# Attention weights kept as single fp32 tiles, their products with the values in two column halves of TensorE's array

### What is the reference?

```python
qkv = hidden_states @ w_attn + b_attn
q, k, v = jnp.split(qkv, 3, axis=-1)          # each reshaped to (B, S, 32, 32)
scores = jnp.einsum('bqhd,bkhd->bhqk', q, k) * SCALE
...
scores = jnp.where(causal[None, None], scores + bias[None], -jnp.inf)
attn = jax.nn.softmax(scores, axis=-1)
out = jnp.einsum('bhqk,bkhd->bqhd', attn, v).reshape(B, S, HIDDEN)
return out @ w_proj + b_proj
```

### Which lines change?

The weights stay in one fp32 tile per slot (20 buffers of pt); the second exponential, the rest and their buffers are gone, and so are GpSimd's part and the low half of the values in the QKV phase (33 values per key and head are stored instead of 98). All 40 products of a head are fp32 with 33 stationary columns. Those of even key tiles write partitions 0 to 32 of p_o, those of odd ones partitions 64 to 96; they are issued four slots at a time, after every fourth slot, even and odd in turn. The four masked products of the last query group begin with a product of zeros for the odd half. ScalarE copies the two halves out with two instructions, TensorE turns 97 rows instead of 65, and VectorE adds the two halves.

```diff
@@ class HeadPlan
-    LAG = 6
-    SOON = 1
-    RAW = 10
-    RING = 9
-    LOWS = 9
+    LAG = 4
+    BATCH = 4
+    PIECE = 512
+    RAW = 20
     HALVES = 2
...
+    def batch(self, s):
+
+        return self.LAG + self.BATCH - 1 if (s + 1) % self.BATCH == 0 else None
@@ phase_qkv, scalar
-                        act.activation(v_out[k % 2][:, :, :, 1:1 + HD].rearrange("p a t d -> p t a d"), turned, ACT.Copy).then_inc(v_high, 1)
-                        act.activation(wide(v_out[k % 2][:, :, :, VS + 1:VC]).rearrange("p a t d -> p t a d"), turned, ACT.Copy
-                                       ).then_inc(v_full, 1)
+                        act.activation(v_out[k % 2][:, :, :, 1:VC].rearrange("p a t d -> p t a d"), turned, ACT.Copy).then_inc(v_full, 1)
@@ phase_attention, gpsimd
+            for k in range(2):
+                step.link(pool.memset(ot[k][:], 0.0))
+            step.link(pool.memset(none[:], 0.0))
...
-                pool.tensor_tensor(pt_l[plan.ring(s, plan.LOWS)][:, c:], pt[s % plan.RAW][:, c:], wide(pt_h[r][:, c:]),
-                                   ALU.subtract).then_inc(low_p, 1)
@@ phase_attention, vector
-                got = p_s[buf][:, 0:QG * OC].rearrange("p (q c) -> p q c", q=QG)
+                got = p_s[buf][:, 0:QG * OC].rearrange("p (q a d) -> p q d a", q=QG, a=2)[:, :, 0:VC, :]
                 dve.wait_ge(item_done, n + 1)
-                dve.reciprocal(share[:], got[:, :, 0]).then_inc(osum_made, 1)
-                dve.tensor_reduce(osum[:], got[:, :, 1:VS].rearrange("p q (a d) -> p q d a", a=2), AX_X, ALU.add).then_inc(item_used, 1)
+                dve.tensor_reduce(osum[:], got, AX_X, ALU.add).then_inc(item_used, 1)
...
-                dve.tensor_tensor(pt_l[plan.ring(s, plan.LOWS)][:, c:], pt[s % plan.RAW][:, c:], wide(pt_h[r][:, c:]), ALU.subtract).then_inc(low_d, 1)
@@ phase_attention, scalar
                 act.activation(pt[s % plan.RAW][:, c:], p_t[s % 2][:, c:], ACT.Exp).then_inc(exp_done, 1)
-                if plan.split[s]:
-                    r = plan.ring(s)
-                    before = plan.ring_before(h, s)
-                    after(act, pv_done, N * before[0] + before[1] + 1)
-                    act.activation(pt_h[r][:, c:], p_t[s % 2][:, c:], ACT.Exp).then_inc(high_made, 1)
...
-                act.activation(ot[u % 2][:], p_o[u % 2][0:VS, :], ACT.Copy).then_inc(ot_copied, 1)
+                for at in (0, ODD):
+                    act.activation(ot[u % 2][at:at + VC, :], p_o[u % 2][at:at + VC, :], ACT.Copy).then_inc(ot_copied, 1)
@@ phase_attention, tensor
                 before = back(h, s, 2, N)
                 if exists(before[0]):
-                    scores_read(pe, *before)
+                    after(pe, exp_done, N * before[0] + before[1] + 1)
...
-            def weigh(h, b, s):
+            def weigh(h, b, at):
...
-                if plan.split[s]:
-                    r = plan.ring(s)
-                    high_ready(pe, h, s)
-                    pe.matmul(p_o[u % 2][0:VS, c:], vs[b][:, k, 0:VS], pt_h[r][:, c:], start=first, stop=False)
-                    low_ready(pe, h, s)
-                    last = pe.matmul(p_o[u % 2][0:VS, c:], vs[b][:, k, 0:VS], pt_l[plan.ring(s, plan.LOWS)][:, c:], start=False, stop=final)
-                else:
-                    after(pe, exp_done, N * h + s + 1)
-                    last = pe.matmul(p_o[u % 2][0:1 + HD, c:], wide(vs[b][:, k, VS:VC]), pt[s % plan.RAW][:, c:], start=False, stop=final)
-                last.then_inc(pv_done, 1)
+                after(pe, exp_done, N * h + at + plan.BATCH)
+                for e in range(at, at + plan.BATCH, 2):
+                    if plan.slots[e][2] == 0 and g == 0:
+                        pe.matmul(p_o[u % 2][ODD:ODD + VC, 0:P], vs[b][:, 0, :], none[:], start=True, stop=False)
+                    for p0 in range(0, HALF, plan.PIECE):
+                        for s in (e, e + 1):
+                            k = plan.slots[s][2]
+                            c = masked_columns(g, k)
+                            lo, hi = max(p0, c), p0 + plan.PIECE
+                            if lo >= hi:
+                                continue
+                            first = k < 2 and lo == c and not (g == 0 and k == 1)
+                            to = ODD * (k % 2)
+                            last = pe.matmul(p_o[u % 2][to:to + VC, lo:hi], vs[b][:, k, :], pt[s % plan.RAW][:, lo:hi], start=first,
+                                             stop=(k >= QG * g + QG - 2 and hi == HALF))
+                            if hi == HALF:
+                                last.then_inc(pv_done, 1)
```

More of the change, by code:

```diff
@@ L27 @@
 HD = D // H
-VS = 2 * HD + 1
-VC = VS + HD + 1
+VC = HD + 1
+ODD = 64
 QG = 4
@@ L370, in phase_qkv @@
         y_l = [sb(f"y_l{k}", [P, HALF], F32R) for k in range(NB)]
-        v_out = [sb(f"v_out{k}", [P, P // HD, TB, VC], F32R) for k in range(2)]
+        v_out = [sb(f"v_out{k}", [P, P // HD, TB, VC]) for k in range(2)]
         rows_raw = sb("rows_raw", [P, HALF])
@@ L391, in phase_qkv @@
         v_ones = sem("v_ones")
-        v_high = sem("v_high")
-        v_ready = sem("v_ready")
         v_full = sem("v_full")
@@ L430, in store @@
                     else:
-                        sp.wait_ge(v_ready, NB * i + k + 1)
+                        sp.wait_ge(v_ones, 2)
                         sp.wait_ge(v_full, NB * i + k + 1)
                         sp.dma_start(a["v_dram"][bass.ds(P // HD * i, P // HD), :, TB * k:TB * k + TB, :].rearrange("a p t d -> p a (t d)"),
-                                     wide(v_out[k % 2][:]).rearrange("p a t d -> p a (t d)")).then_inc(v_stored[k % 2], 16)
+                                     v_out[k % 2][:].rearrange("p a t d -> p a (t d)")).then_inc(v_stored[k % 2], 16)
             staggered(sp, KT, lambda i, b: None, store)
@@ L479, in _ @@
             for k in range(2):
-                for one in (0, VS):
-                    dve.memset(wide(v_out[k][:, :, :, one:one + 1]), 1.0).then_inc(v_ones, 1)
-            dve.wait_ge(v_ones, 4)
+                dve.memset(v_out[k][:, :, :, 0:1], 1.0).then_inc(v_ones, 1)
             dve.wait_ge(rows_in, 32)
@@ L486, in _ @@
             dve.wait_ge(bias_in, 16)
[L488 to L494, removed]
             def weights(i, b):
@@ L515, in results @@
                         dve.tensor_tensor(y_l[k][:], y[k % 2][:], wide(y_h[k][:]), ALU.subtract).then_inc(y_split, 1)
[L516 to L519, removed]
             staggered(dve, KT, weights, results)
@@ L525, in turn_v @@
                 pe.wait_ge(y_biased, NB * (3 * i + 2) + k + 1)
-                after(pe, v_ready, NB * i + k - 1)
                 after(pe, v_full, NB * i + k - 1)
@@ L582, in __init__ @@
         assert max(t for t, _ in self.items) < n
-        self.split = [i not in (1, 12, 19, 26) for i in range(n)]
-        assert sum(self.split) % self.RING == 0 and sum(self.split) % self.LOWS == 0
-        self.low = [None if not x else "P" if i in (3, 8, 11, 14, 18, 23, 24, 27, 29, 31, 32, 33, 37) else "D" for i, x in enumerate(self.split)]
+        assert n % self.BATCH == 0 and self.LAG % self.BATCH == 0 and self.BATCH % 2 == 0
+        assert all((x + 1) % self.BATCH == 0 for x in self.ends)
+    def batch(self, s):
+        return self.LAG + self.BATCH - 1 if (s + 1) % self.BATCH == 0 else None
     def pieces(self, u):
@@ L595, in width @@
         return P * (QG * self.groups[x[1]] + x[2] + 1)
[L597 to L605, removed]
     def present(self, h):
@@ L654, in phase_attention @@
     NI = len(plan.items)
-    NS = sum(plan.split)
     assert NI % 2 == 0 and N % plan.RAW == 0 and N % 2 == 0 and NG % 2 == 0 and len(plan.ahead) % 2 == 0
@@ L659, in phase_attention @@
     KR = ROWS + 4
-    OC = 80
+    OC = P
+    OR = ODD + VC
     HQ = NT // 2
@@ L670, in phase_attention @@
         ks = [sb(f"ks{b}", [P, T], F32R) for b in range(3)]
-        vs = [sb(f"vs{b}", [P, NT, VC], F32R) for b in range(3)]
+        vs = [sb(f"vs{b}", [P, NT, VC]) for b in range(3)]
         top = sb("top", [P, NT, 2])
@@ L676, in phase_attention @@
         pt = [sb(f"pt{k}", [P, HALF]) for k in range(plan.RAW)]
-        pt_h = [sb(f"pt_h{k}", [P, HALF], F32R) for k in range(plan.RING)]
-        pt_l = [sb(f"pt_l{k}", [P, HALF], F32R) for k in range(plan.LOWS)]
-        ot = [sb(f"ot{k}", [VS, HALF]) for k in range(2)]
+        none = sb("none", [P, P])
+        ot = [sb(f"ot{k}", [OR, HALF]) for k in range(2)]
         share = sb("share", [P, QG])
-        osum = sb("osum", [P, QG, HD])
+        osum = sb("osum", [P, QG, VC])
         p_s = [ps(f"p_s{k}", [P, CHUNK]) for k in range(2)]
@@ L700, in phase_attention @@
         exp_done = sem("exp_done")
-        high_made = sem("high_made")
-        low_p = sem("low_p")
-        low_d = sem("low_d")
         pv_done = sem("pv_done")
@@ L713, in heads @@
                 body(h, h % 3)
[L715 to L722, removed]
-            if plan.split[s]:
```

(83 more changed lines are left out.)

### Where does the old version spend its time?

How to read it: one execution, slowest core, us unless ns; L and a number is a source line. 1 busy time by engine, 2 the same in 40 slices (tenths; PEclk the granted TensorE clock), 3 DMA queues, 4 the chain that set the end, 5 groups by cost and what they waited for, 6 DMA issues and landing times. The chain is left out here.

```text
span 2579.7 us, 36280 instructions
## 1 busy us (share of the span) xinstructions
PE 2422.9 (94%) x11776; PEld 1699.6 (66%) x11776; DVE 1671.8 (65%) x2946; ACT 1353.1 (52%) x2944; POOL 666.9 (26%) x593
## 2 busy tenths in 40 slices
PE   6789999999959999999999999999999989988999
PEld 5677777787725556555565556555565558867887
DVE  6833222222248888898988888898988843445444
ACT  2211111111118888888888888888888851011000
POOL 5300000000003333334343333334343332221111
PEclk9999999999959999999999999999999989989999
DMA  5543333333362223131313223131313021121001
GB/s 163 172 136 124 124 127 112 109 127 111 108 151 51 56 59 69 46 76 39 76 40 75 55 60 68 47 76 39 76 39 76 2 98 41 49 86 46 33 33 41
DMA packets 70140, 200.83 MB, mean 78 GB/s; under 512 B 10460, under 2 KB 27868, under 8 KB 63708
## 3 DMA queue, kind: packets, MB, share of 16 engines
q1 hardware_dynamic: 62952, 174.90, 24.2%
q0 software_dynamic: 7040, 24.12, 3.1%
HBM read 122.15 MB, written 76.32 MB: 77 GB/s over the span
## 5 line engine op out<-in xcount | busy, mean ns | idle before, releaser
L812 DVE TENSOR_REDUCE top<-p_s 128x1 f32<-128x1024 f32 (+7 forms) x768 | 692.7, 911 | 147.2 <-PE p_s L981 81.5
L922 ACT ACTIVATE pt<-p_t 128x512 f32<-128x512 f32 (+3 forms) x1280 | 692.3, 541 | 169.0 <-PE p_t L1028 83.5
L792 POOL TENSOR_TENSOR pt_l<-pt,pt_h 128x512 fp32r<-128x512 f32 (+3 forms) x416 | 494.1, 1197 | 875.1 <-ACT pt_h L927 824.9
L927 ACT ACTIVATE pt_h<-p_t 128x512 fp32r<-128x512 f32 (+3 forms) x1152 | 625.7, 543 | 0.0
L1025 PE MATMUL p_t<-qs,ks 100*128 100x512 f32 (+3 forms) x1280 | 545.9, 427 | 24.6 <-ACT pt_h L927 23.4
L872 DVE TENSOR_TENSOR pt_l<-pt,pt_h 128x512 fp32r<-128x512 f32 (+3 forms) x736 | 454.4, 628 | 16.9 <-ACT pt_h L927 14.7
L1045 PE MATMUL p_o<-pt_h,vs 128*65 128x512 f32 (+3 forms) x1152 | 428.8, 372 | 0.0
L978 PE MATMUL p_s<-ks,qs 100*128 100x512 f32 (+3 forms) x1280 | 400.0, 385 | 30.2 <-DMA qs<-rows_scratch 24.4
L1047 PE MATMUL p_o<-pt_l,vs 128*65 128x512 f32 (+3 forms) x1152 | 414.0, 360 | 0.0
L1025 PEld LDWEIGHTS p_t<-qs,ks 100*128 100x128 f32 x1280 | 247.4, 193 | 174.8 <-ACT pt_h L927 116.1
L99 PE MATMUL p_y<-xh,wq_h 128*128 128x512 f32 x768 | 307.3, 400 | 28.5 <-DVE y L511 18.6
(11 more groups left out here) (158 smaller groups left out, 3018.5 us busy)
## 6 DMA issues: line engine op xcount, KB each, us to landing
v_scratch<-v_out SPq DMA_DIRECT2D x32, 784.0 KB, 3.6
vs<-v_scratch SPq DMA_DIRECT2D x32, 784.0 KB
qs<-qh_scratch SPq DMA_DIRECT2D x64, 256.0 KB
ks<-kh_scratch SPq DMA_DIRECT2D x64, 256.0 KB
wq_raw<-in_w_qkv POOLq DMA_DIRECT2D x24, 512.0 KB, 4.3
h_scratch<-w_row SPq DMA_DIRECT2D x16, 512.0 KB, 3.9
qh_scratch<-y_h SPq DMA_DIRECT2D x32, 256.0 KB, 2.8
ql_scratch<-y_l SPq DMA_DIRECT2D x32, 256.0 KB, 3.3
```

The source lines that it names most:

```text
L792: pool.tensor_tensor(pt_l[plan.ring(s, plan.LOWS)][:, c:], pt[s % plan.RAW][:, c:], wide(pt_h[r][:, c:]), ALU.subtract).then_inc(low_p, 1)
L812: dve.tensor_reduce(top[:, t, c // CHUNK:c // CHUNK + 1], p_s[buf][:, 0:width], AX_X, ALU.max).then_inc(item_used, 1)
L922: act.activation(pt[s % plan.RAW][:, c:], p_t[s % 2][:, c:], ACT.Exp).then_inc(exp_done, 1)
L927: act.activation(pt_h[r][:, c:], p_t[s % 2][:, c:], ACT.Exp).then_inc(high_made, 1)
```

### How fast was the old version?

| | before |
| --- | --- |
| time, median of 2 runs | 2587.19 us (2582.6 to 2591.78) |
| profiled execution | 2581.38 us, span 2579.7 us |
| TensorE matmul (PE) busy | 2422.9 us, 94% |
| VectorE (DVE) busy | 1671.8 us, 65% |
| ScalarE (ACT) busy | 1353.1 us, 52% |
| GpSimd (POOL) busy | 666.9 us, 26% |
| ScalarE, first exponential (pt), 1280 | 692.3 us |
| ScalarE, second exponential (pt_h), 1152 | 625.7 us |
| VectorE, subtractions (pt_l), 736 | 454.4 us |
| GpSimd, subtractions (pt_l), 416 | 494.1 us |
| VectorE, row maxima (top), 768 | 692.7 us |
| granted TensorE clock, mean | 0.971 |

### Did it help?

New time over old: 1.0569, so slower.

The kernel with the change takes 2730.11 us (2729.35 to 2730.88, 2 runs) against 2587.19 us: a ratio of 1.0569, 95% interval 1.0547 to 1.0592. It is slower by 143 us.

What follows compares the result with a forecast made beforehand. TensorE was taken as the bound, though not alone, in attention. The terms summed as 2587 - 125 + 15 + 58 - 10 = 2525 us; the forecast given was 2515 us, range 2430 to 2700.

Steps and rivals of the forecast that it cites:

- about 125 of the 145 us back: Attention phase: of about 145 us of TensorE weight loads waiting for ScalarE and VectorE, about 125 us would be saved.
- 15 us charged for the groups: Attention: groups of four products hold TensorE about 2 us at a time against two score buffers, costing 15 us.
- The product term: TensorE in attention: fp32 products take 18.9 us a head against 18.1; with entering and leaving halves, 58 us more in all.
- the alternative that I named and gave less weight: Products in attention: four pass times a group, 15.1 us a head, 121 us more saved, time 2404; no chance given.
- The switches: TensorE in attention: entering and leaving the column halves twenty times a head, estimated at 1 us a head.
- The projection: Projection phase: small gains, 10 us in all.
- The strongest way to the other side: Attention products: halves don't overlap for fp32, 12.2 us more a head, 390 us, time near 2,830; slower overall had 0.25.

Runs made afterwards that it cites:

- the shorter exponentials: Each exponential done on the first 128 columns only, against the kernel with the change: 2663.22 us.

### Why was the prediction wrong?

The prediction was 2515 us, range 2430 to 2700; measured were 2730. Waits and gaps below are counted from the starts of all matmuls in 24 heads of the traces. Step by step:

- **The main cause of the slowdown is waiting, not work.** Issuing the products four slots at a time holds TensorE for 1.84 us at a stretch. ScalarE has two score tiles to work on (about 1.1 us) and VectorE the two tiles that it takes row maxima of (p_s); both run dry, standing 2.21 and 1.84 us at one group of the trace, and TensorE then waits for them. TensorE's waits for the two grew from 1.48 to 6.82 us a head, 5.34 of the 5.88 us that each of the 32 heads grew, or 171 us in all. With the products issued two slots at a time and nothing else altered, the kernel took 2598.8 us and left 0.72 us of waits. With a third score buffer in place of the second output buffer it took 2628.8 us and left 0.13 us of waits for ScalarE; with row maxima over 256 columns only as well, which leaves out most of VectorE's work on them, it took 2518.3 us with a head of 40.80 us, below the 41.46 of the kernel before.
- **The step that failed: "about 125 of the 145 us back", and 15 us charged for the groups.** It has two errors. First, the 145 us were read from the waits of the weight loads (54.7 and 20.4 us in 700). Weight loads overlap the matmul stream, so most of that wait was hidden under the matmul before. The matmuls' own wait was 11.7 us in 700, and the count gives 1.48 us a head, 47 us in all: there was little to get back. Second, less work on ScalarE and VectorE was taken for less waiting. Their busy time did fall, to 54% of a stretch in mid-attention where I had said 60%, but the wait follows from when they are fed, not from how much they have to do. I had both numbers, a group of about 2 us and two tiles of 0.55 us of ScalarE's work each, and didn't set them against each other. In place of -110 us stand +171 us.
- **The second copy had no term at all.** The change makes ScalarE copy each finished query group out with two instructions (1.21 us) in place of one, right behind a group of products. 3.32 of the 5.37 us a head that TensorE waits for ScalarE stand behind these copies. With all products written to one half, which also leaves out the second copy, 0.46 us were left there, and the 2.06 us at the other places did not change. So by this comparison about 2.9 us a head, some 90 of the 171 us, needed the second copy as well as the groups of four. With groups of two both copies stay, and only 0.2 us a head are waited behind them. The copy was not varied alone, so its share is inferred from the comparison of these two kernels.
- **The product term was too dark.** I had counted five pass times for a group of four, 18.9 us a head against 18.1. The passes of an even and an odd product start 6 ns apart and a full group takes four pass times, 1.84 us; with all products in one half it takes 3.55 us. From start to start, the gap behind a group included, the products cost 619 us before and 534 us after: 85 us less, where I had 26 us more. So the alternative that I named and gave less weight (first passes together) was the true one. It pulls the other way than the waits and hid a part of their size. The Trainium skill, TensorEngine Tiling (Array Packing), Key Properties, says that tiles of the array can execute weight loads and matmuls in parallel. The traces agree, with a factor of 1.93 for two halves.
- **The switches cost more than estimated.** 1 us a head was estimated for them as the extra cost. They went from 0.98 to 2.48 us, 1.5 us more, since the four single fp32 products of the kernel before had paid 149 ns on the way in and 96 ns on the way out each as well. That is 48 us in 32 heads where I had 32, partly offset by smaller gaps elsewhere (5.70 to 4.59 us), the gaps inside the split products being gone. Key Properties of the same page of the Trainium skill says that a change of tiling mode drains TensorE. The gaps of 152 ns on entering and 96 ns on leaving fit that, but they stand as well at products that have no partner in the other half, so no run here ties them to the two halves.
- **The projection gained more than said:** attention began 32 us earlier (702 instead of 735 us into the span), not 10. The idle time ahead of the projection's first matmuls of a product went from 28.5 us, for VectorE, to 10.0 us; where the rest came from was not tested.
- **The strongest way to the other side was not the one that came.** I named halves that don't overlap for fp32 (2,830 us). They do overlap. What came was a wait that I had priced at 15 us. The 2,830 also doesn't follow from my own terms: 2587 - 125 + 15 + 390 - 10 is 2857, and 2889 with the switches. With all products in one half the kernel takes 3107 us, because the wrong terms for waiting are in that sum too: it waits 4.82 us a head for the two engines, against 1.48 before the change.

The account of a head, from the gaps in the starts of the matmuls: stream +0.15 us, waits +5.34, entering and leaving the halves +1.50, other gaps -1.11, together +5.88 us, 188 us in 32 heads. Measured over the whole attention phase it is 182 us (1358 to 1540). Less the 32 us of the projection this gives the 150 us between the two profiled spans (2579.7 and 2729.2 us). The 85 us that the products gave back lie in this account under the other gaps and the stream: the gaps inside the split products are gone, while others have grown, as between the two matmuls of a 1,024-column score piece, where the median went from 25 to 99 ns. That their weight loads find less stream to hide under is my reading and was not tested.

### What carries over to other kernels?

Grouping work on the bound engine to save switches has a price in buffers: compare how long the group holds that engine with how much work the buffers of its consumers hold, and keep the first below the second (here 1.84 us against 1.1 us lost, 0.98 us against 1.1 us held). Then look at what a consumer does first when the group is over: a copy ahead of the next exponential lengthened the wait more than a longer group did (3.55 us in place of 1.84 us of group left the waits for ScalarE away from the copies at 2.06 us a head). Read lost time from the waits of the matmuls and the gaps in their starts, not from the waits of the weight loads. And where one hand-off is mended, look for the next in line: with ScalarE's gone, VectorE's grew from 1.45 to 3.65 us a head.

### What did the runs show of the hardware?

Two fp32 products with 33 stationary columns each and 512 moving ones run at the same time in the two column halves, both passes of each: 1.84 us for four against 3.55 us in one half. The Trainium skill, TensorE: Matmul & The Clock Gate, Measured speedup vs the span model, has 2.38 times for three column tiles with 32 output rows and 512 columns. The 1.93 times for two halves here fits such a gain, with a higher share of the ideal at 512-column fp32 passes. Going into the halves left a gap of 152 to 154 ns on average and out of them 96 ns, in the kernel after and in those with the third buffer or the shorter exponentials. All products in one half left the same gaps (152 and 96 ns), and so did the single fp32 products with 33 stationary columns of the kernel before (149 and 96 ns); its split products with 65 stationary columns left 19 ns behind them. Not all of the gap on entering is the switch's: behind a 512-column score matmul it is 197 ns, and a split product there had 103 ns before. After leaving, the weight load of the matmul that follows isn't loaded ahead: it starts with that matmul (1502.42 for both in the timeline of the kernel after).
